# Attention outputs brought back to tokens by TensorE transposes in place of f32 products with the identity

### What does this kernel compute?

```python
x = x + _L0_conv_ref(_gn(x), ...)       # _gn: group norm, 32 groups of 6 channels
x = x + _L1_conv_ref(_gn(x), ...)
# each layer, 12 heads of 16 channels, 196 tokens:
qkv = x.reshape(B, HW, C) @ qkv_w + qkv_b
attn = jnp.einsum('bqd,bkd->bqk', q, k) * scale + rel_h[:, :, :, :, None] + rel_w[:, :, :, None, :]
attn = jax.nn.softmax(attn, axis=-1)
out = jnp.einsum('bqk,bkd->bqd', attn, v)        # back to (B, H, W, C)
out = out @ proj_w + proj_b
```

### What was edited?

A second constant, pick, is built in the set-up: the identity with its columns put in another order, the 68 used ones first (17 for each of the four heads), then the other 60. The job "ot" now calls TensorE's transpose with o_sb and all 128 columns of pick. Each call writes 128 columns of the bank, 68 of use; the next call begins 68 columns on and writes over the other 60. The reads of VectorE stay as they were.

```diff
         ident = sb("ident", [128, 128])
+        pick = sb("pick", [128, 128])
...
                     for h in range(2):
                         for g in range(GROUPS):
                             at = (h * GROUPS + g) * HG * (HD + 1)
-                            last = nc.tensor.matmul(
-                                ps[0:HT, at:at + HG * (HD + 1)], o_sb[p2][:, g, h * HT:h * HT + HT],
-                                ident[:, :].rearrange("p (j x) -> p j x", x=PW)[:, :, 0:HD + 1],
-                                start=True, stop=True)
+                            last = nc.tensor.transpose(ps[0:HT, at:at + 128], o_sb[p2][:, g, h * HT:h * HT + HT],
+                                                       pick[:, :])
                     last.then_inc(s_ot_ps, 1)
...
+            used = HG * (HD + 1)
+            by_head = ident[:, :].rearrange("p (j x) -> p j x", x=PW)
+            nc.vector.tensor_copy(pick[:, 0:used].rearrange("p (j x) -> p j x", j=HG), by_head[:, :, 0:HD + 1])
+            nc.vector.tensor_copy(pick[:, used:128].rearrange("p (j x) -> p j x", j=HG), by_head[:, :, HD + 1:PW])
```

### What does the profiler show before the change?

One profiled execution on the slowest core, in us unless ns is written; L12 is line 12 of the kernel. 1 busy time (PEld: TensorE's weight loads), 2 busy tenths in 40 slices (PEclk: granted clock), 3 DMA queues, 4 the chain that ended last, 5 costly groups with the idle time before them and its releaser, 6 DMA issues.

```text
span 1971.3 us, 85928 instructions
## 1 busy us (share of the span) xinstructions
PE 1904.9 (97%) x34944; PEld 1558.5 (79%) x34944; DVE 1436.1 (73%) x3566; ACT 1364.7 (69%) x3201; POOL 713.3 (36%) x1796
## 2 busy tenths in 40 slices
PE   0799999999999999999999999999999999999998
PEld 0688888888888888888888888888888888888885
DVE  6477777777777777777777777777777777777774
ACT  0277777777777777777777777777777777777775
POOL 0333433334334334334334333343343343343331
PEclk9999999999999999999999999999999999999999
DMA  1434444444444444444344344444444444444430
GB/s 38 101 93 110 103 100 110 103 102 108 104 100 109 103 102 107 102 107 105 100 110 104 99 110 106 100 104 108 100 107 104 101 108 102 107 104 100 112 97 23
DMA packets 142177, 197.86 MB, mean 100 GB/s; under 512 B 26455, under 2 KB 109656, under 8 KB 141786
## 3 DMA queue, kind: packets, MB, share of 16 engines
q1 hardware_dynamic: 141786, 192.36, 39.3%
HBM read 97.74 MB, written 57.80 MB: 79 GB/s over the span
## 4 chain that ended last, share of the span: by engine, by line
PE 93%; issue 3%; DVE 2%; POOL 1%; ACT 0%; DMA 0%; POOLq 0%; SPq 0%; DVEq 0%; ACTq 0%
PE ps_m L402 24%; PE ps_max L511 17%; PE ps_o L543 17%; PE ps_sc L524 13%; PE ps_m L463 10%; PE ps_m L477 6%; PE ps_m L419 2%; PE ps_m L487 2%; PE ps_m L468 1%; PE ps_m L425 1%; DVE k_st L658 0%; POOL yo L837 0%; DVE v_st L651 0%; POOL xn L814 0%; POOL xn_lo L827 0%
## 5 line engine op out<-in xcount | busy, mean ns | idle before, releaser
L701 DVE TENSOR_REDUCE mx<-ps_max 98x2 f32<-98x392 f32 x1536 | 834.9, 558 | 237.3 <-PE ps_max L511 223.4
L574 ACT ACTIVATE probs<-ps_sc 98x392 f32<-98x392 f32 x1536 | 735.4, 496 | 216.8 <-PE ps_sc L524 171.8
L511 PE MATMUL ps_max<-k_st,q_st 124*98 124x196 f16 x3072 | 538.1, 257 | 0.6 <-DVE mx L701 0.3
L524 PE MATMUL ps_sc<-q_st,k_st 125*98 125x196 f16 x3072 | 511.7, 247 | 0.6 <-ACT probs L574 0.5
L511 PEld LDWEIGHTS ps_max<-k_st,q_st 124*98 124x98 f16 x3072 | 293.8, 125 | 200.1 <-issue 157.6
L543 PE MATMUL ps_o<-probs,v_st 98*32 98x196 f32 x6144 | 388.7, 340 | 2.0 <-issue 1.2
L524 PEld LDWEIGHTS ps_sc<-q_st,k_st 125*98 125x98 f16 x3072 | 320.9, 124 | 3.4 <-ACT probs L574 1.8
L752 DVE TENSOR_TENSOR rel_hl<-ps_m,rel_hi 128x504 f16<-128x504 f32 (+1 forms) x384 | 216.2, 563 | 85.5 <-ACT rel_hi L619 85.5
L785 POOL TENSOR_TENSOR msq<-mv 96x2 f32<-96x2 f32 x128 | 24.6, 192 | 630.5 <-DVE mv L727 630.5
L619 ACT ACTIVATE rel_hi<-ps_m,is_lo 128x504 f16<-128x504 f32 (+1 forms) x384 | 225.7, 588 | 31.6 <-PE ps_m L463 31.3
L463 PE MATMUL ps_m<-q_st,rel_st 64*32 64x36 f16 (+1 forms) x14336 | 238.0, 208 | 0.2 <-DVE gsm L767 0.2
(11 more groups left out here) (72 smaller groups left out, 3051.3 us busy)
## 6 DMA issues: line engine op xcount, KB each, us to landing
q_st<-q_dram SPq DMA_DIRECT2D x128, 294.0 KB, 3.9
k_st<-k_dram SPq DMA_DIRECT2D x256, 147.0 KB, 3.9
q_dram<-qk_hl SPq DMA_DIRECT2D x128, 147.0 KB, 2.6
k_dram<-qk_hl SPq DMA_DIRECT2D x128, 147.0 KB, 2.8
q_st<-rel_hl SPq DMA_DIRECT2D x256, 73.5 KB
q_st<-rel_hl SPq DMA_DIRECT2D x256, 64.3 KB
xa<-in_x SPq DMA_DIRECT2D x64, 147.0 KB
x<-yo SPq DMA_DIRECT2D x64, 147.0 KB
```

Source lines behind the costliest of these rows:

```text
L511: last = nc.tensor.matmul(ps_max[head % 2][0:HT, h * TOK:h * TOK + TOK], q_st[u.n % QB][0:R_MAX, head, h, :], k_st[u.n % QB][0:R_MAX, head ...
L524: last = nc.tensor.matmul(ps_sc[head % 2][0:HT, kt * TOK:kt * TOK + TOK], k_st[u.n % QB][0:STACK, head, kt * HT:kt * HT + HT], q_st[u.n % ...
L574: nc.scalar.activation(probs[head][:, :, :], ps_sc[head % 2][0:HT, 0:2 * TOK].rearrange("p (k t) -> p k t", k=2), ACT.Exp, scale=1.0 / (QS ...
L701: nc.vector.reduce_max(mx[u.r % 2][:, head, :], ps_max[head % 2][0:HT, 0:2 * TOK].rearrange("p (q k) -> p q k", q=2), axis=AX.X).then_inc( ...
```

### How long did it take before?

| what | value |
|---|---|
| median of three runs | 1974.27 us |
| profiled execution, its own time | 1973.15 us |
| its span | 1971.3 us |
| granted TensorE clock, share of full speed | 0.996 |
| TensorE products busy | 1904.9 us |
| TensorE weight loads busy | 1558.5 us |
| VectorE busy | 1436.1 us |
| ScalarE busy | 1364.7 us |
| GpSimd busy | 713.3 us |

### What did the forecast say?

TensorE was taken to bound the kernel, busy for 1904.9 of 1971.3 us. Saving 0.36 us a unit, times 128, is 46 us, so 1974.3 - 46 = 1928 us, range 1922 to 1943.

### What happened to the run time?

Change in run time: -2.3%.

The kernel after takes 1927.26 us, median of four runs (1927.0 to 1927.9), against 1974.03 us for the kernel before beside it. The ratio is 0.9765, with a 95% interval of 0.9753 to 0.9776: faster, by 46.8 us or 2.3%.

What follows compares the result with a forecast made beforehand.

Steps and rivals of the forecast that it cites:

- TensorE bounds the kernel, and the step's time comes off the round: Whole kernel: TensorE busy 1904.9 of 1971.3 us; what leaves its stream shortens the round, which comes 128 times.
- Six single passes: Step back to tokens: six f32 products, twelve passes in 1.01 us, become six single passes of 0.65 us.
- The danger named: Step back to tokens: 128-column f32 transpose, matrix not plain identity, takes two passes, 1.30 us, kernel 2011 us; slower 0.03.
- 0.108 us a pass: Step back to tokens: moved columns bound a transpose pass, 0.0825 us for 98 columns scaled to 128; six are 0.65 us.
- Up to a third of the gain given back by VectorE or ScalarE: Freeing banks for ps_max and ps_sc: VectorE (1.25 us) or ScalarE (0.50 us) may return up to a third.
- A microsecond at most for the two copies of the set-up: Set-up: its two copies cost about a microsecond at most.
- What set the 84 ns a pass before: Step back to tokens before: 84 ns a pass, more than 68 columns seem to need, close to f32 transposes' 82.5 ns.

### Why was the prediction right?

The main cause of the 46.8 us: the step that brings the attention outputs back to tokens has six TensorE passes a unit in place of twelve, and takes 0.65 us in place of 1.01 us on the engine that sets the pace of the whole kernel. (1.01 - 0.65) x 128 units is 46.1 us. With the same 128 columns moved by f32 products instead of transposes, the kernel took 2011.28 us and the step twelve passes in 1.31 us: twice the transposes' 0.65 us. The single pass is the gain, and the wider move is a price paid out of it: with 96 columns in place of 128 the transposes took 0.49 us and the kernel 1906.91 us.

Point by point:

- **TensorE bounds the kernel, and the step's time comes off the round.** Right. Five changed kernels bear it out; the third column is the change of the step times 128, the last is what was measured, against the kernel before at 1973.48 us unless another is named:

| step back to tokens | its time on TensorE, us | change x 128, us | kernel, us | measured change, us |
|---|---|---|---|---|
| f32 product, 68 columns (before) | 1.01 | 0 | 1973.48 | 0 |
| f32 product, 128 columns | 1.31 | +38.4 | 2011.28 | +37.8 |
| f32 product, 34 columns | 0.98 | -3.8 | 1972.18 | -1.3 |
| f32 product, 68 columns, 66 tokens as weights | 0.72 | -37.1 | 1935.67 | -37.8 |
| transpose, 128 columns (after) | 0.65 | -46.1 | 1927.26 | -46.8, from 1974.03 |
| transpose, 96 columns | 0.49 | -66.6 | 1906.91 | -66.6 |

With 34 columns the kernel shows only 1.3 of the 3.8 us, as the next product takes back 0.015 us of the 0.03 us in each unit. In the others the step's change arrives to within 0.7 us, and ScalarE's total wait for TensorE's scores goes with it: 171.8 us before, 208.5 us with the 128-column product, 126.0 us after, 106.0 us with the 96-column transpose.

- **Six single passes, forecast because four f32 transposes of the input tile xa had left four records.** Right: 768 records for 128 units. The danger named, that a permuted matrix would make it two passes and the kernel 2011 us, did not come; the f32 product with 128 columns is what that would have looked like, and it took 2011.28 us.
- **0.108 us a pass, scaled from 0.0825 us for 98 columns to 128.** Right: 0.65 / 6 = 0.108 us. With 96 columns the pass takes 82 ns, so the price does follow the columns there. The forecast took the columns for the bound from a transpose with only 24 weight columns, and that holds for the 128 columns of this step; it said nothing of the weight load, which is the bound of the products before.
- **Up to a third of the gain given back by VectorE or ScalarE.** Not needed: nothing was given back. The weight loads for the maxima (ps_max) waited 42.1 us for VectorE, where it was 42.2 us in the kernel before, and ScalarE's wait for the scores of the exponentials (ps_sc) shrank by 45.8 us.
- **A microsecond at most for the two copies of the set-up.** On the safe side: they take 197 and 184 ns, and the first step back to tokens starts at 112.1 us, where in the kernel before it starts at 112.3 us.
- **What set the 84 ns a pass before.** The prediction only noted that 68 columns would seem to need less and took the measured pace, which was enough for the sum. The runs say what it was: halving the moved columns to 34 changed the step by 0.03 us and the kernel by 1.3 us, while loading 66 weight columns in place of 98 brought the pass from 84 to 60 ns and the kernel to 1935.67 us. The f32 weight load of 98 columns ran longer than the 68 columns moved. It also bears on why 60 unused columns are cheap in the transpose: with 96 moved columns a pass takes 82 ns, about what the products took with 68, and the step from 96 to 128 columns costs 26 ns more. Whether a transpose of 68 columns would take less than 82 ns is not shown: no run has so few, and the load of a transpose is shorter than that of a product (below).

The Trainium skill, "TensorE: Matmul & The Clock Gate", section "LDWEIGHTS (loading the stationary operand)", prices a weight load by its columns, at columns / 1.2 ns. An estimate by that rule is 82 ns for 98 columns, beside the 84 ns a pass measured, and 55 ns for 66, beside 60 ns, so for these f32 loads the trace agrees to a few nanoseconds. It does not for the f16 products of the same kernel that load 128 columns, for which the same estimate is 107 ns: twelve of them start 0.94 us apart from first to last, 85 ns each, load included. Nor do moved columns always cost 0.84 ns: the f32 products of probabilities and values move 196 columns with 32 weight columns, each of four heads into its own 32 partitions, and eight records take 0.46 us, 57 ns each. Both stand in the timeline of the kernel before:

```profile
1000.96 0.54 PE L543 MATMUL ps_o<-probs,v_st 98*32 98x196 f32 x8
1001.42 0.37 PE L511 MATMUL ps_max<-k_st,q_st 124*98 124x196 f16 x2
...
1010.35 0.25 PE L402 MATMUL ps_m<-xn_hi,w_hi 98*128 98x196 f16 x1
...
1011.29 0.25 PE L402 MATMUL ps_m<-xn_hi,w_lo 96*128 96x196 f16 x1
```

The granted clock was 0.996 before and 0.996 after, full speed (2.4 GHz), with 128 columns a transpose. The Trainium skill, "TensorE: Matmul & The Clock Gate", section "Part 4: PE-mode transpose", says that the clock's full ratio does not engage for transposes, because they do not count as busy in the same way. Short runs of six among f16 products show none of it here; a long run of transposes alone was not part of these kernels.

### What carries over to other kernels?

Where a matrix is only reordered on TensorE, look at the number of records for each call in the trace: an f32 product showed two and an f32 transpose one, and a permuted identity gave the reordering in the same pass at no extra time. For an f32 product of this form, price a pass from start to start by the longer of its weight load and its moved columns (60 ns with 66 and 68 columns, 84 ns with 98 and 68, 109 ns with 98 and 128); columns that hide behind the weight load cost next to nothing, whether they are used or not (34 of 68 were worth 1.3 us of 1973). Read the pace of other forms from their own rows, as f16 loads and products into 32 partitions had another one. Then check who sets the pace: here what was taken from the round's TensorE stream came back 128 times, and the idle time of the engines behind it shrank by as much.

### What did the runs show that was not expected?

- Moving half the columns of an f32 product, 34 in place of 68, took 0.03 us off twelve passes (1.01 to 0.98 us); the load of the 98 weight columns held the pace.
- A pass cost the same in transpose mode and as a product once both moved 128 columns, 108 and 109 ns. Its weight load was shorter in transpose mode all the same: a record of 127 ns in place of 165 ns for the same 98 columns (first with the transposes, then with the products). With 128 columns moved that did not show in the pace.

```profile
L478 PEld LDWEIGHTS ps_m<-pick,o_sb x768: 124/127/132, 112.0 to 1915.5; 128*98 128x98 f32 x192
L478 PEld LDWEIGHTS ps_m<-pick,o_sb x1536: 161/165/167, 113.1 to 2001.4; 128*98 128x98 f32 x192
```

- The Trainium skill, "FP8 and Floating Point Precision", section "TensorE Precision Notes", has true f32 as four passes through the array. The trace shows two records for each f32 product, at 109 ns for 128 columns, or about 0.85 ns a column, while an f16 pair of 196 columns takes 0.17 us from ps_max to ps_sc, 0.44 ns a column. Measured in time that is about four times the f16 price for the product, which agrees with four passes, but it comes as two records at half the rate each; the transpose is one record at that same half rate, twice the f16 price.
